# Attention denominators from the keys' Gram matrix, and values four heads side by side, in a graph layer on one core

**Trace summary.** The page is one execution under the profiler, slowest core; times in us unless marked ns, Lnnn a source line. Parts: engine busy times, 40 slices in busy tenths (PEclk is TensorE's granted clock), DMA queues, the critical chain, the costliest instruction groups (busy, mean ns, idle before and its releaser), DMA issues. The chain is left out here.

```text
span 1708.9 us, 26460 instructions
## 1 busy us (share of the span) xinstructions
PE 1528.9 (89%) x7494; PEld 886.4 (52%) x7495; DVE 1081.3 (63%) x2151; ACT 639.5 (37%) x1217; POOL 577.1 (34%) x643
## 2 busy tenths in 40 slices
PE   5899998699999999999869999999996099999686
PEld 3344443233333333333356777777774099999632
DVE  5888888256666666666546687878776534444266
ACT  1232222244444444444424545454542022323232
POOL 3000000377777777777500010101012411111274
PEclk9999999699999999999979999999997599999855
DMA  3222222498887888888566676666641487222154
GB/s 104 72 86 86 88 91 71 177 304 263 265 262 252 260 265 264 264 261 261 181 146 148 143 164 160 165 160 163 161 108 66 140 271 252 71 71 71 62 149 133
DMA packets 161527, 285.37 MB, mean 167 GB/s; under 512 B 28712, under 2 KB 94621, under 8 KB 161453
## 3 DMA queue, kind: packets, MB, share of 16 engines
q1 hardware_dynamic: 109596, 143.96, 30.0%
q0 software_dynamic: 42640, 132.14, 24.6%
q10 hardware_dynamic: 9216, 8.39, 1.6%
HBM read 238.71 MB, written 45.69 MB: 166 GB/s over the span
## 5 line engine op out<-in xcount | busy, mean ns | idle before, releaser
L783 POOL DMA_INDIRECT e_hid<-proj_kept,n_src x416 | 396.0, 952 | 410.7 <-issue 405.3
L798 PE MATMUL e_ps_h<-n_w1b,e_attr 128*128 128x512 f32 x832 | 393.6, 611 | 25.9 <-DVE e_hid L910 14.1
L910 DVE TENSOR_TENSOR e_hid<-e_ps_h,e_hid 128x1024 f32<-128x1024 f32 x207 | 252.6, 1223 | 150.8 <-PE e_ps_h L798 98.0
L942 ACT ACTIVATE e_hid<-e_hid 128x1024 f32<-128x1024 f32 x207 | 218.6, 1056 | 296.7 <-DVE e_hid L910 295.1
L798 PEld LDWEIGHTS e_ps_h<-n_w1b,e_attr 128*128 128x128 f32 x832 | 148.1, 190 | 274.0 <-issue 165.1
L1692 POOL DMA_INDIRECT rows_kept<-u_z,u_row x50 | 50.2, 1003 | 415.9 <-DVE u_row L1603 386.5
L1958 ACT ACTIVATE m_hT<-m_ps_h,w_b 128x128 f32<-128x128 f32 x256 | 73.1, 368 | 197.5 <-PE m_ps_h L1919 197.5
L1919 PEld LDWEIGHTS m_ps_h<-m_zT,m_w_tile 128*128 128x128 f32 x1024 | 125.9, 194 | 4.9 <-DVE m_zT L1986 1.7
L1195 PE MATMUL u_ps_h<-u_xT,v_w 128*128 128x128 f32 (+1 forms) x800 | 125.6, 281 | 2.2 <-issue 1.2
L1919 PE MATMUL m_ps_h<-m_zT,m_w_tile 128*128 128x128 f32 x1024 | 126.6, 277 | 1.0 <-DVE m_zT L1986 1.0
L1928 PE MATMUL m_ps_y<-w_w,m_hT 128*128 x512 | 120.9, 379 | 0.0
(11 more groups left out here) (310 smaller groups left out, 1974.4 us busy)
## 6 DMA issues: line engine op xcount, KB each, us to landing
e_attr<-in_attrT SPq DMA_DIRECT2D x34, 768.0 KB
u_head_b<-qT_kept SPq DMA_DIRECT2D x96, 256.0 KB
w_w<-in_ew SPq DMA_DIRECT2D x32, 512.0 KB, 5.7
u_head_a<-qT_kept SPq DMA_DIRECT2D x48, 256.0 KB
m_z<-rows_kept ACTq DMA_DIRECT2D x64, 128.0 KB, 2.1
outs_kept<-m_y POOLq DMA_DIRECT2D x64, 128.0 KB, 2.2
e_hid<-proj_kept,n_src POOLq DMA_INDIRECT x416, 4.2
proj_kept<-a_proj SPq DMA_DIRECT2D x24, 256.0 KB, 2.0
```

The source lines that it names most:

```text
L783: nc.gpsimd.indirect_dma_start(out=hid[slot][0:r, lane, :], out_offset=None, in_=d["proj"][:, :], in_offset=bass.IndirectOffsetOnAxis(ap=c ...
L798: last = nc.tensor.matmul(ps_h[j][0:r, lane % 2, :], attr[p][:, at:at + r], w1b[:, :], start=True, stop=True)
L910: last = nc.vector.tensor_tensor(hid[slot][:, 2 * j:2 * j + 2, :], ps_h[j][:, :, :], hid[slot][:, 2 * j:2 * j + 2, :], ALU.add)
L942: last = nc.scalar.activation(hid[slot][:, 2 * j:2 * j + 2, :], hid[slot][:, 2 * j:2 * j + 2, :], ACT.Relu)
```

**Timings so far.**

| | us |
|---|---|
| median of 3 runs | 1720.09 (1716.05 to 1723.48) |
| the profiled execution: time, span of its trace | 1710.87, 1708.9 |
| TensorE (PE) busy over the span | 1528.9 (89%) |
| VectorE (DVE) busy | 1081.3 (63%) |
| ScalarE (ACT) busy | 639.5 (37%) |
| GpSimd (POOL) busy | 577.1 (34%) |
| key products of the node phase (L680, DVE), 25 | 110.6, mean 4.4 each |
| products of the update phase (L1490, DVE), 48 | 109.6, mean 2.3 each |
| sums of the update phase (L1231, PE), 384 records | 87.6 |

**Reference program.**

```python
q = q * scale                                  # scale = 32 ** 0.25
v1 = concat([ones, v], axis=-1)                # the column of ones gives the denominator
qn = normalize(q) * (scale * temperature); kn = normalize(k) * scale
vN = v1 / N
kv_mod = einsum('bhni,bhnj,bhne->bhije', kn, kn, vN)
kv = einsum('bhnd,bhne->bhde', kn, vN)
vsum = sum(vN, axis=-2)
y = 0.5 * einsum('bhni,bhnj,bhije->bhne', qn, qn, kv_mod) \
    + scale ** 2 * einsum('bhnd,bhde->bhne', qn, kv) + scale ** 4 * vsum
out = (y[..., 1:] / y[..., :1]).reshape(N, 256) @ Wproj.T + bproj
```

**Modification.** The values lose their column of ones: keys and values share one tile `kv` (96 columns per head), and the values are 32 columns per head, so that four heads stand side by side in TensorE's array in place of two, in the sums of the node phase and in those of the update phase. The denominator is taken from another form: the tail product of the node phase now multiplies the keys' features with the keys too, which leaves the Gram matrix of the keys and their sum (`gram`, `linear`). In the update phase one product of the Gram matrix with the plain queries, one VectorE operation and a narrow product with `per_head` give it. Queries are scaled by ScalarE head by head, and their last features are made by GpSimd. VectorE's order in a node tile is changed. A unit of the update phase is four heads of 256 nodes, its loads have one pair of semaphores per buffer, and a tile is finished two iterations later. The bias of the values is no longer added to the sums in the edge phase, but once to a bias of the update phase.

```diff
@@ node phase, VectorE
-                def keys(t, i, p, r, between):
-                    nc.vector.tensor_tensor(proj[p][0:r, :], ps_p[0:r, :], b1_all[0:r, :], ALU.add)
-                    nc.vector.tensor_tensor(raw..., ps_k..., bqk_all..., ALU.add).then_inc(raw_ready, 1)
-                    between()
+                def keys(t, i, p, r, more):
+                    nc.vector.tensor_tensor(raw..., ps_k..., bqk_all..., ALU.add).then_inc(raw_ready, 1)
+                    nc.vector.tensor_tensor(proj[p][0:r, :], ps_p[0:r, :], b1_all[0:r, :], ALU.add)
+                    if more:
+                        spread(t + 2, i + 1, p, tile_rows(t + 2))
                     dve.wait_ge(sq_ready, t + 1)
                     nc.vector.tensor_reduce(ssq[0:r, :], sq[0:r, :, :], X, ALU.add).then_inc(ssq_ready, 1)
+                    if more:
+                        gather_spread(t + 2, i + 1, p, tile_rows(t + 2))
...
-                    nc.vector.tensor_tensor(qk[p][0:r, :, 0:HD], raw[0:r, :, :],
-                                            norm[0:r, :].unsqueeze(2).to_broadcast([r, 2 * H, HD]), ALU.mult)
-                    nc.vector.tensor_tensor(qk[p][0:r, :, FAR:FAR + HQ], qk[p][0:r, :, 0:HQ], qk[p][0:r, :, HQ:HD], ALU.mult)
+                    nc.vector.tensor_tensor(kv[p][0:r, :, 0:HD], raw[0:r, H:2 * H, :],
+                                            norm[0:r, H:2 * H].unsqueeze(2).to_broadcast([r, H, HD]), ALU.mult)
+                    nc.vector.tensor_tensor(kv[p][0:r, :, FAR:FAR + HQ], kv[p][0:r, :, 0:HQ], kv[p][0:r, :, HQ:HD], ALU.mult)
@@ node phase, ScalarE, behind the copy of the keys
+                    for h in range(H):
+                        last = nc.scalar.activation(qs[p][0:r, h, 0:HD], raw[0:r, h, :], ACT.Copy, scale=norm[0:r, h:h + 1])
+                    last.then_inc(q_scaled, 1)
+                    nc.scalar.activation(qs[p][0:r, :, HD:ONE], qs[p][0:r, :, 0:ONE - HD], ACT.Copy).then_inc(q_copied, 1)
@@ node phase, GpSimd
+                    nc.gpsimd.tensor_tensor(qs[p][0:r, :, FAR:FAR + HQ], qs[p][0:r, :, 0:HQ], qs[p][0:r, :, HQ:HD], ALU.mult).then_inc(q_far, 1)
@@ node phase, TensorE
-                        at = TW * (h % 2)
-                        nc.tensor.matmul(ps_s[h // 2][at:at + VW, :], v1[p][0:r, h, 0:VW], feat[p][0:r, h, :],
+                        at = HD * (h % PER)
+                        nc.tensor.matmul(ps_s[h // PER][at:at + HD, :], kv[p][0:r, h, TW:KW], feat[p][0:r, h, :],
                                          start=False, stop=False, skip_group_check=True)
-                    for j in range(H // 2):
-                        last = nc.tensor.matmul(ps_tail[:, j * VN:(j + 1) * VN], qk[...], v1[...], ...)
+                    for h in range(H):
+                        at = TW * (h % 2)
+                        last = nc.tensor.matmul(by_pair(ps_tail)[at:at + TW, h // 2, :], kv[p][0:r, h, 0:TW], kv[p][0:r, h, :], ...)
@@ update phase, TensorE
+                def start_inner(g):
+                    nc.tensor.matmul(ps_i[:, 0:w], c["gram"][:, g % 2, :], plain[p][:, 0:w], ...).then_inc(s["inner_done"], 1)
...
-                    nc.tensor.matmul(ps_a[p][:, :], c["tail_sums"][:, j, :], tail[p][:, :], ...)
+                    for k in range(2):
+                        nc.tensor.matmul(ps_a[p][k * TW:(k + 1) * TW, 0:w], c["tail_sums"][:, g % 2 * 2 + k, :], tail[p][:, k, 0:w], ...)
                     for b in range(FB):
-                        for k in range(2):
-                            last = nc.tensor.matmul(ps_a[p][k * TW:k * TW + VW, :], c["sums"][:, b, 2 * j + k, :], head_b[2 * p + k][:, b, :], ...)
+                        pe.wait_ge(s["heads_made"], 2 * g + b // 2 + 1)
+                        for h in range(PER):
+                            last = nc.tensor.matmul(ps_a[p][h * HD:(h + 1) * HD, 0:w], c["sums"][:, b, g % 2 * PER + h, :], head_b[p][:, b, h, 0:w], ...)
...
-                    for at in range(FIN):
-                        last = nc.tensor.transpose(ps_y[0:r, at, :, :], yT[g % 2][:, at * step:at * step + r], c["ident"][:, :])
+                    for at in range(2):
+                        nc.tensor.transpose(ps_y[0:r, at, :, :], yT[p][:, n0:n0 + r], c["ident"][:, :])
+                        last = nc.tensor.matmul(ps_d[units[-1] % 2][0:r, at, :], inner[p][:, n0:n0 + r], c["per_head"][:, :], ...)
@@ update phase, VectorE
+                    nc.vector.scalar_tensor_tensor(inner[p][:, 0:w], ps_i[:, 0:w], c["linear"][:, g % 2:g % 2 + 1], plain[p][:, 0:w],
+                                                   ALU.add, ALU.mult).then_inc(s["inner_made"], 1)
@@ edge phase, VectorE
-            if first:
-                add_value_bias()
@@ tiles finished behind
-FIN = 4
+FIN = 2
```

More of the change, by code:

```diff
@@ L52 @@
 VN = 96
-PW = VN // 2
+KW = TW + HD
+QUADS = 2
+PER = H // QUADS
 ONE = HD + HQ - 1
@@ L201, in _ @@
                 nc.gpsimd.memset(c["zeros"][:, :], 0.0).then_inc(filled, 1)
-                pool.wait_ge(filled, 4)
+                pool.wait_ge(filled, 5)
+                for k in range(PER):
+                    nc.gpsimd.memset(c["per_head"][k * HD:(k + 1) * HD, k:k + 1], 1.0).then_inc(masks_made, 1)
+                pool.wait_ge(masks_made, PER)
                 nc.gpsimd.affine_select(out=c["ident"][:, :], in_=c["ident"][:, :], compare_op=ALU.not_equal,
@@ L224, in _ @@
                 link(nc.vector.memset(c["eps"][:, :], LN_EPS))
-                link(nc.vector.memset(c["sums"][:, :, :, :], 0.0))
+                link(nc.vector.memset(c["gram"][:, :, :], 0.0))
                 link(nc.vector.memset(c["tail_sums"][:, :, :], 0.0))
@@ L367, in _, with store_qT @@
                 sp.dma_start(sharp[:, 0:H], rows(a["temperature"], P, H)).then_inc(weights_in, 16)
-                sp.dma_start(c["bv_all"][:, :], rows(a["bqkv"], P, D, 2 * D)).then_inc(weights_in, 16)
-                def store_qT(t, n, p, r):
+                with nc.allow_non_contiguous_dma(reason="a bias as two columns"):
+                    sp.dma_start(c["bv"][:, :], a["bqkv"][2 * D:3 * D].rearrange("(k f) -> f k", f=P)).then_inc(weights_in, 16)
+                def store_qT(n, i, p, r):
                     sp.wait_ge(qT_ready, n)
                     carry_wait(sp, c["carrier_sp"])
-                    sp.dma_start(d["qT"].rearrange("(c k) n -> k c n", c=H // 2)[:, :, bass.ds(t * P, r)], qT[p][:, :, 0:r]).then_inc(qT_stored[p], 16)
+                    for k in range(2):
+                        sp.dma_start(d["qT"][:, bass.ds(i, 1), :, k, p, 0:r].rearrange("f b j n -> f (b j) n"), qT[p][k * TW:(k + 1) * TW, :, 0:r]).then_inc(qT_stored[p], 16)
                 def body(t, i, p, r, nr):
@@ L467, in keys @@
                     link.end()
[L469 to L472, removed]
+                for p in range(2):
+                    spread(p, 0, p, P)
+                    gather_spread(p, 0, p, P)
+                    centre(p, 0, p, P)
                 dve.wait_ge(weights_in, 96)
@@ L478, in body @@
                     more = known_before(t, NT - 2)
[L480 to L484, removed]
+                    keys(t, i, p, r, more)
                     if more:
@@ L488, in _ @@
                 each_tile(dve, body)
-                for j in range(H // 2):
[L490 to L493, removed]
+                for g in range(QUADS):
+                    dve.wait_ge(quad_ready, g + 1)
+                    nc.vector.tensor_copy(roll[g][:, :].rearrange("e (b u i) -> e b u i", b=FB, u=LINES), rolled(quad[g])).then_inc(roll_ready, 1)
+                dve.wait_ge(gram_read, 1)
+                for k in range(2):
+                    at = k * TW
+                    last = nc.vector.tensor_scalar(c["tail_sums"][at:at + TW, :, k * HD:(k + 1) * HD], by_pair(ps_tail)[at:at + TW, :, TW:KW],
+                                                   tail_scale[at:at + TW, :], None, ALU.mult)
+                last.then_inc(sums_read, 1)
+                dve.wait_ge(sums_read, 1)
             @block.scalar
@@ new lines, in _ @@
+                for h in range(H):
+                    rows_at, to = h % 2 * TW, h % PER * HD
+                    frm = by_pair(ps_tail)[rows_at:rows_at + HD, h // 2, :]
+                    nc.scalar.activation(c["gram"][to:to + HD, h // PER, to:to + HD], frm[:, 0:HD], ACT.Copy, scale=0.5 / N)
+                    last = nc.scalar.activation(c["linear"][to:to + HD, h // PER:h // PER + 1], frm[:, ONE:ONE + 1], ACT.Copy, scale=1.0 / (N * SCALE ** 2))
+                last.then_inc(gram_read, 1)
@@ L585, in _ @@
+                for g in range(QUADS):
+                    place_quad(nc, act, c, ps_s, quad_turned, quad_placed, g)
+                act.wait_ge(gram_read, 1)
+                act.wait_ge(quad_placed, QUADS)
             @block.tensor
@@ L643, in body @@
                     last.then_inc(qk_done, 1)
+                    if known(t, 1):
+                        pe.wait_ge(p_ready, t)
+                    for k in range(2):
```

(117 more changed lines are left out.)

500 lines of the change are left out of this document (215 added, 285 removed).

**Predicted.** VectorE was taken to pace the node phase and TensorE, 99% busy, the update phase; gains of 25, 3, 30 and about 4 us made 62 us off 1720, so 1660 us, between 1628 and 1698 us.

**Effect.** Slower: a run takes 2.7% more time than it did.

The changed kernel takes 1766.03 us (median of 4, 1763.09 to 1768.63) against 1718.07 us before (median of 4): a ratio of 1.0274, with a 95% interval from 1.0242 to 1.0307. It is slower, by 48 us. The profiled execution has a span of 1763.2 us against 1708.9 us.

A forecast was written before the change was run, and what follows sets the result against it.

The forecast's parts named there:

- way to the other side: Update phase: loads under one semaphore with 128 KB more, 3 us ScalarE wait per unit, 0.11 us records; about 1730 us; slower 0.06.
- a unit shortened by 1.2 us: Update phase: narrower products, less the added Gram product, were to save about 1.2 us in each unit.
- A gain of 30 us: Update phase: about 1.2 us saved per unit over 25 units was to give 30 us.
- The products of four heads side by side: Update phase, TensorE: 32 records of half the columns instead of 16, 0.07 to 0.08 us each, 2.4 us for 3.65 us.
- The tail product: Update phase, TensorE: the narrower tail product was to save 0.4 us per unit.
- the Gram product: Update phase, TensorE: the added product with the Gram matrix was to cost 0.5 us per unit.
- The period of a unit: Update phase before the change: about 15.5 us per unit, from 99 TensorE records, 320 in 50 us.
- The sum: Whole kernel: the gains of the node and update phases were to total 62 us off 1720.
- 25 us and 3 us more at its end: Node phase: 25 tiles were to give 25 us, and two folds for four at its end some 3 us.
- VectorE's work: Node phase: halved scaling of queries and keys and the multiplication behind it were to save about 0.4 us per tile.
- The two waits that the new order was to fill: Node phase: VectorE's waits before squares' row sums (0.38 us) and norms (0.28 us), filled by other steps; 0.6 us saved per tile.
- where 4 us were forecast: End of the update phase: finishing two tiles instead of four behind the last unit was to give about 4 us.

**Why the prediction was wrong.**

**The main cause.** The forecast was 1660 us, faster; measured were 1766 us, against 1718 us before. The changed kernel describes the two tail loads of a unit of the update phase (128 KB each) as 2 times 64 rows, where one load of 128 rows stood before. They ran at a DMA share of 0.12, which fits two of the 16 DMA engines, and 12.5 us of SyncE's time went into issuing them. The next unit's loads went out 6.3 us late, ScalarE waited for them 97.5 us in all (4.2 us each time), and the update phase grew by 77.0 us. With only those two loads issued as four DMAs of 64 rows the kernel took 1677.5 us, 88 us less. The converse holds too: the kernel before, with its one tail load described as 2 times 64 rows (the second group one row off), took 1766.3 us for 1713.8 us, in one execution. That full queues are what holds SyncE is inferred from its long issues; no view shows the queues.

**The step that failed.** The prediction took TensorE (99% busy) as what sets the update phase and counted only its products and their sizes. Its sum has no term for the loads, and no reason is given for leaving them out; it names only one semaphore per unit and 128 KB more, as a way to the other side. Neither bytes nor semaphores nor the DMA share of 0.66 in the rows of before say how a load is spread. The change to the loads, which the excerpt of the diff doesn't show, does: the outermost entry of the tail load's source had gone from 128 rows to `[WIDE, 2]`. In place of a unit shortened by 1.2 us, the runs showed one lengthened from 17.2 to 20.8 us by loads that came late.

**The way to the other side.** It was seen that a unit's loads could come late, with ScalarE waiting 3 us per unit and a time of about 1730 us, and 0.06 was given to it. The wait was right in kind and came out at 4.2 us, but both reasons given for it were wrong. One semaphore for the whole unit and 128 KB more were still there when all loads of a unit (head_a, plain and tail) were cut into DMAs of 32 or 64 rows, and ScalarE then waited 3.0 us for them up to the last first-layer instruction, and 7.6 us with what follows. The 1730 us are not worked out: 3 us in each of 25 units, nothing gained by the products and the 32 us gained elsewhere add up to about 1760 us. And a wait cost more than its length, which no term foresaw. TensorE stands idle for 3.3 to 3.4 us in each unit shown (up to 1099.1 us, and from 1116.2 to 1119.7 us), and behind such a gap its granted clock falls: from 1102 to 1104 us it reads 0.50, that is 1.2 GHz for 2.4. The first-layer instructions of the update phase were busy for 136.8 and 83.0 us (two groups), and for 116.5 and 73.5 us with all loads cut: 30 us, though not one of them had changed.

**The update phase without the narrow loads.** A gain of 30 us was forecast; with all loads cut it is 41.5 us (421.9 to 380.4). The products of four heads side by side were forecast at 0.07 to 0.08 us per record and 2.4 us per unit, and take 0.06 us and 1.93 us, where two side by side took 3.63 us. The tail product went from 1.10 to 0.65 us and the Gram product costs 0.60 us, near the forecast (0.4 us less and 0.5 us more). The mechanism was right and the term of the products too small. The period of a unit was misread too: it was 17.2 us before, with some 110 TensorE records, and not 15.5 us with 99. The sum didn't use it.

**The load of head_a.** It has an outermost dimension of 4 in both kernels (512 KB per unit). Before, it cost nothing that a run could show: with it cut into DMAs of 32 rows the kernel before took 1722.8 us for 1715.3 us. In the changed kernel, with the tail loads already mended, ScalarE still waited 21.1 us for it, and the time was 1677.5 us against 1651.7 us with head_a and plain cut as well. So with the tails mended and head_a as it was, the change gains 38 us and not the 62 us of the forecast.

**The node phase.** Forecast were 25 us and 3 us more at its end; at the first gather of the edge phase 19.9 us are there. A tile takes 9.8 us for 10.5 us, which gives 16.5 us; the end gave 5.8 us, and the first tile's products start 2.4 us later than before. VectorE's work fell by 0.4 us per tile, as forecast. The two waits that the new order was to fill fell by about 0.3 us per tile where 0.6 us were forecast: over the stretch up to 260 us the wait for the squares went from 7.9 us to 3.0 us and the one for the norms from 5.9 us to 4.3 us. A wait of VectorE between two steps of its own statistics went too (4.1 us to 0.3 us), but a new one appeared, 6.1 us for the next tile's x. The two stores of the turned queries hold SyncE for 1.43 us, where one took 0.38 us, and the load of x is issued behind them; that this makes x late was not tested.

**The sum, once the loads are mended.** With all loads cut the kernel takes 1651.7 us, 62 us under the kernel before in the same session, and the forecast was 62 us. That the two agree is in part luck. By the spans of the traces the node phase gave 22 us for 28 forecast, the update phase 41.5 us for 30, and from its last first-layer instruction to the first expert product, where 4 us were forecast, it took 83.3 us for 81.4: nothing gained. The forecast of the time was wrong by what it left out.

**What to carry to other kernels.**

Look at the outermost dimension of every DMA that a change rewrites, and compare it with the load it replaces: in this kernel the DMA share followed it (0.25 for 4, 0.12 for 2), and the same 256 KB per unit took SyncE some 0.6 us to issue as 128 rows, where described as 2 times 64 they cost 50 to 90 us of the kernel's time. Several loads of 32 or 64 rows are cheaper than one of 2 times 64, even at 0.45 to 0.6 us of SyncE's time each, as long as SyncE has that time; with 24 more of them at the end of the update phase of the kernel before, ScalarE waited 13.4 us where it had waited 4.3 us. A narrow load that costs nothing can become the limit once the rest gets faster, as the 512 KB load with an outermost dimension of 4 did here. Where the busy share of every engine falls at once, look at the DMA share in stretches of 2 us and at how long the issuing engine stays at one DMA, not at the averages.

**What the runs showed of the hardware that was not expected.**

- A narrow DMA can hold the engine that issues it. Two DMAs of 2 times 64 rows (DMA share 0.12) kept SyncE for 12.5 us behind a load of 512 KB with an outermost dimension of 4 (share 0.25), and for 7.8 us when that load was cut into four of 32 rows. The cost can also appear at the next, harmless DMA: in the kernel before with its tail load as 2 times 64 rows, a store of 128 KB took 8.4 us to issue, where it took 0.43 us without that. How many descriptors a queue takes before it holds SyncE was not measured.
- Four products side by side with 32 columns each took 1.93 us for 32 records of 256 moving columns, two side by side with 33 columns took 3.63 us for 16 records of 512: the same heads and nodes, 1.9 times as fast. The page "TensorEngine Tiling (Array Packing)" of the Trainium skill, section "When to Use Tiling", gives four column tiles for 32 columns, and the rows agree.
- GpSimd multiplied 128 rows of 8 times 16 floats in 2.96 us, where VectorE takes 0.29 us for the same shape. It lies beside the products, and no engine is recorded as waiting for it.
